# Preparing the last layer's weights later, and turning x by element-wise transfers in a five-layer recurrent network

### Which function is being tuned?

```python
# B, IN, H, OUT, L = (2048 rows, 256, 256, 128, 5); ALPHA = 0.5; steps = 30
x_emb = x @ W_in.T + b_in
Wsc = Ws * scales[:, None, None]
h0 = jnp.zeros((L, x.shape[0], H), x.dtype)
def step(h, _):
    pre = jnp.concatenate([x_emb[None], h[:-1]], axis=0)
    tgt = jnp.tanh(jnp.einsum('lbi,loi->lbo', pre, Wsc) + bs[:, None, :])
    h_new = (1.0 - ALPHA) * h + ALPHA * tgt
    return (h_new, None)
h_final, _ = jax.lax.scan(step, h0, None, length=steps)
return h_final[-1] @ W_head.T + b_head
```

### What does the change do?

Layer 4's weights are scaled on GpSimd before the factors; TensorE turns them after layer 2's second product, and ScalarE and VectorE split them a wave later. For chunks 1 to 3, SyncE's queue writes x with its columns on the partitions into a new tile `x_cols`, by six transfers in which every element of 4 bytes is by itself; TensorE's transposes of those chunks go, and chunk 1's input product moves from wave 2 to wave 22. The bias product moves into chunk 0's input product. In the first two steps of each layer the low passes of both halves come after all high ones, and a layer's first step makes its high part straight from the tanh, ahead of the sum.

```diff
@@ -245,10 +248,13 @@
             def load_matrix(l):
                 sp.dma_start(w_rows[:, l], Ws[l].rearrange("(b p) i -> p b i", p=P)).then_inc(w_rows_in[l], 16)
 
-            def load_x(c):
-                if c > 0:
-                    sp.wait_ge(xT_mm, c)
-                sp.dma_start(x_rows[:], x[c * CH:(c + 1) * CH, :].rearrange("(n p) i -> p n i", p=P)).then_inc(x_in, 16)
+            def load_x():
+                sp.dma_start(x_rows[:], x[0:CH, :].rearrange("(n p) i -> p n i", p=P)).then_inc(x_in, 16)
+
+            def load_columns(c):
+                for k in range(HB):
+                    sp.dma_start(x_cols[:, c - 1, k, :], x[c * CH:(c + 1) * CH, k * P:(k + 1) * P].rearrange("n p -> p n"),
+                                 allow_slow_non_contiguous=True).then_inc(x_cols_in[c], 16)
...
-            load_x(0)
+            load_x()
...
-            load_x(1)
+            for c in range(1, NCH):
+                load_columns(c)
             for c in range(NCH):
-                if c + 2 < NCH:
-                    load_x(c + 2)
                 store_y(c)
             sp.wait_ge(y_stored, 16 * NCH)
...
-            row_guards(4)
+            scale_rows(4)
             pool.wait_ge(row_pow_done, 2)
             nc.gpsimd.tensor_scalar(flat(col_back[:, 2:L, :]), flat(row_pow[:, 2:L, :].bitcast(f32)),
                                     HALF * HALF / G_UP, None, ALU.mult).then_inc(back_done, 1)
             layer_factors(LEAST)
-            scale_rows(4)
             for p in range(LEAST + 1, TOP + 1):
...
             def product_t0(c):
                 pe.wait_ge(xT_hi_done if c == 0 else xT_done, c + 1)
@@ -372,6 +385,7 @@
                     for o in range(HB):
                         passes_hi(ps[:, bank + o, :], a_hi, a_lo, xT_hi, o, k, True)
                     if c == 0 and k == 0:
+                        product_bias()
                         transpose_matrix(1)
...
                 if i == 0:
-                    transpose_x(0)
...
+                    transpose_x()
...
-                for o in range(HB):
+                def high_passes(o):
                     if n == 0 and Z_BANK[l] + o == COL_BANK:
                         pe.wait_ge(col_y, len(COLUMNS))
                     if n > 0 and w not in FOLD:
                         pe.wait_ge(tanh_done[l], HB * (n - 1) + o + 1)
                     for k in range(HB):
                         passes_hi(ps[:, Z_BANK[l] + o, :], w_hi[:, l], w_lo[:, l], t_hi[l - 1][:, parity], o, k, w == 0)
+
+                def low_passes(o):
                     if o == 0:
                         pe.wait_ge(split_done[l - 1], splits_until(l - 1, m))
                     for k in range(HB):
                         last = pass_lo(ps[:, Z_BANK[l] + o, :], w_hi[:, l], t_lo[l - 1][:, parity], o, k)
                     last.then_inc(mm_done[l], 1)
+
+                for o in range(HB):
+                    high_passes(o)
+                    if n >= LOW_LAST:
+                        low_passes(o)
+                if n < LOW_LAST:
+                    for o in range(HB):
+                        low_passes(o)
...
                     n = s - (l - 2)
                     if (s, l) == (0, 2):
                         first_product()
-                        transpose_matrix(4)
                     elif 0 <= n < TOTAL and not (l == 2 and i == WAVES1):
                         layer(l, n)
                     if (s, l) == (1, 2):
+                        transpose_matrix(4)
+                    elif (s, l) == (1, 3):
                         shared_columns(1)
-                        pe.wait_ge(u_done, HB)
-                        transpose_x(1)
-                    elif (s, l) == (1, 3):
+                    elif (s, l) == (2, 2):
                         shared_columns(2)
                     elif (s, l) == (2, 3):
                         shared_columns(3)
-                        product_t0(1)
                 if s == HEADT_AT:
                     transpose_head()
                 if 0 < c < NCH and i == HEAD_AT:
@@ -505,9 +520,7 @@
                         pe.wait_ge(head_back_done, 1)
                     head(c - 1)
                 if c + 1 < NCH:
-                    if c > 0 and i == WAVES - AHEAD:
-                        transpose_x(c + 1)
-                    elif c > 0 and i == WAVES - AHEAD + 2:
+                    if i == WAVES - AHEAD + 2:
                         product_t0(c + 1)
                     elif i == WAVES - AHEAD + 4:
                         product_u(c + 1)
...
             def x_high():
                 return nc.scalar.copy(flat(xT_hi[:]), flat(ps[:, SETUP_BANK:SETUP_BANK + HB, :])).then_inc(xT_hi_done, 1)
+
+            def x_high_of_columns(c):
+                act.wait_ge(x_cols_in[c], 16 * HB)
+                act.wait_ge(t0_mm, HB * c)
+                nc.scalar.copy(flat(xT_hi[:]), flat(x_cols[:, c - 1])).then_inc(xT_hi_done, 1)
...
@@ -620,33 +638,30 @@
                         weight_high(3)
                     elif s == 1 and l == 1:
                         high_part(1)
-                        weight_high(4)
                         act.wait_ge(back_done, 2)
                     elif s == 1 and l == 2:
                         tanh_columns(0)
                     elif s == 2 and l == 1:
-                        act.wait_ge(xT_mm, 2)
-                        x_high()
+                        weight_high(4)
+                        high_part(2)
+                        act.wait_ge(back_done, BACKS)
+                    elif s == 2 and l == 2:
                         tanh_columns(1)
-                        act.wait_ge(back_done, BACKS)
                     elif s == 2 and l == 3:
                         tanh_columns(2)
                     elif s == 3 and l == 3:
                         tanh_columns(3)
                     if l == 2 and i == FROM_PSUM - 1 and s < TOTAL:
                         keep_u(c)
-                    if l == 2 and s > HI_ON_DVE and 0 < i < WAVES1 and s < TOTAL:
+                    if l == 2 and s > HI_ON_DVE + 1 and 0 < i < WAVES1 and s < TOTAL:
                         high_part(s)
...
-                if s == 3:
-                    target0(1)
-                if 0 < c and c + 1 < NCH:
+                if c + 1 < NCH:
                     if i == WAVES - AHEAD + 1:
-                        act.wait_ge(xT_mm, c + 2)
-                        x_high()
+                        x_high_of_columns(c + 1)
                     elif i == WAVES - AHEAD + 3:
                         target0(c + 1)
...
+            def x_low_of_columns(c):
+                dve.wait_ge(xT_hi_done, c + 1)
+                nc.vector.tensor_tensor(flat(xT_lo[:]), flat(x_cols[:, c - 1]), flat(xT_hi[:]).bitcast(f32),
                                         ALU.subtract).then_inc(xT_done, 1)
...
             weight_low(2)
             row_maxima(4)
+            row_guards(4)
+            row_ups(4)
...
@@ -784,11 +806,14 @@
                 for o in range(HB):
                     t = tgt[1][:, 0, o, :]
                     dve.wait_ge(tanh_done[1], o + 1)
+                    nc.vector.tensor_scalar(t_hi[1][:, 0, o, :], t, h_col[:, 0, o:o + 1], T_UP[0], ALU.add,
+                                            ALU.mult).then_inc(first_hi, 1)
+                row_powers(2, 4)
+                for o in range(HB):
+                    dve.wait_ge(first_hi, o + 1)
+                    t = tgt[1][:, 0, o, :]
                     nc.vector.tensor_scalar(t, t, h_col[:, 0, o:o + 1], None, ALU.add).then_inc(first_add, 1)
                     dve.wait_ge(first_add, o + 1)
-                    nc.vector.tensor_scalar(t_hi[1][:, 0, o, :], t, T_UP[0], None, ALU.mult).then_inc(first_hi, 1)
-                for o in range(HB):
-                    dve.wait_ge(first_hi, o + 1)
                     nc.vector.scalar_tensor_tensor(out=t_lo[1][:, 0, o, :], in0=tgt[1][:, 0, o, :], scalar=T_UP[0],
                                                    in1=t_hi[1][:, 0, o, :], op0=ALU.mult,
                                                    op1=ALU.subtract).then_inc(first_lo, 1)
...
                         dve.wait_ge(tanh_done[l], HB * m + o + 1)
+                        last = nc.vector.tensor_scalar(t_hi[l][:, parity, o, :], t[:, o, :], h_col[:, l - 1, o:o + 1],
+                                                       T_UP[0], ALU.add, ALU.mult)
+                    last.then_inc(hi_part[l], 1)
+                    dve.wait_ge(hi_part[l], splits_until(l, m))
+                    for o in range(HB):
                         last = nc.vector.tensor_scalar(t[:, o, :], t[:, o, :], h_col[:, l - 1, o:o + 1], None, ALU.add)
                     last.then_inc(first_done, 1)
                     dve.wait_ge(first_done, (n // WAVES) * (LAST - 1) + l - 1)
-                if high_here:
+                if high_here and w > 0:
                     nc.vector.tensor_scalar(t_hi[l][:, parity], t, T_UP[w], None, ALU.mult).then_inc(hi_part[l], 1)
...
```

(36 more changed lines are left out.)

### What does the profiler show before the change?

How to read it: one execution, slowest core, us unless ns; L and a number is a source line. 1 busy time by engine, 2 the same in 40 slices (tenths; PEclk the granted TensorE clock), 3 DMA queues, 4 the chain that set the end, 5 groups by cost and what they waited for, 6 DMA issues and landing times.

```text
span 857.0 us, 11071 instructions
## 1 busy us (share of the span) xinstructions
PE 843.2 (98%) x4047; PEld 394.7 (46%) x4047; DVE 675.8 (79%) x754; ACT 722.6 (84%) x996; POOL 9.7 (1%) x29
## 2 busy tenths in 40 slices
PE   8899999999999999999999999999999999999996
PEld 6444444444444444444444444444444444444443
DVE  6698778777897877777888878778798878778876
ACT  4589989898888989989798898989878898898984
POOL 2100000000000000000000000000000000000000
PEclk9999999999999999999999999999999999999998
DMA  4000000000000000000000000000000000000000
GB/s 133 26 1 0 1 2 1 1 0 1 1 1 13 1 0 1 1 1 25 1 1 1 13 2 1 0 1 1 1 1 0 11 3 1 1 1 0 1 1 13
DMA packets 6365, 5.63 MB, mean 7 GB/s; under 512 B 412, under 2 KB 6312, under 8 KB 6312
## 3 DMA queue, kind: packets, MB, share of 16 engines
q1 hardware_dynamic: 6144, 4.92, 1.8%
q10 hardware_dynamic: 168, 0.01, 0.0%
HBM read 3.88 MB, written 1.05 MB: 6 GB/s over the span
## 4 chain that ended last, share of the span: by engine, by line
PE 97%; DVE 1%; issue 1%; ACT 1%; POOL 0%; POOLq 0%; DVEq 0%; ACTq 0%
PE ps L223 32%; PE ps L230 31%; PE ps L225 31%; PE ps L477 1%; PE ps L362 0%; PE ps L396 0%; ACT tgt L593 0%; POOL wn_rows L284 0%; PE ps L405 0%; PE ps L336 0%; DVE g L852 0%; ACT t L530 0%; DVE t_lo L815 0%; DVE g L841 0%; DVE t_lo L685 0%
## 5 line engine op out<-in xcount | busy, mean ns | idle before, releaser
L593 ACT ACTIVATE tgt<-ps,bias,back 128x512 f32<-128x512 f32 x616 | 462.0, 776 | 98.0 <-PE ps L230 96.4
L815 DVE SCALAR_TENSOR_TENSOR t_lo<-tgt,t_hi 128x1024 f16<-128x1024 f32 x307 | 376.1, 1225 | 155.6 <-ACT t_hi L611 148.2
L223 PE MATMUL ps<-t_hi,w_hi 128*128 128x512 f16 x1248 | 473.8, 380 | 2.7 <-ACT tgt L593 1.4
L225 PE MATMUL ps<-t_hi,w_lo 128*128 128x512 f16 x1248 | 473.7, 380 | 0.0
L230 PE MATMUL ps<-t_lo,w_hi 128*128 128x512 f16 x1248 | 371.0, 379 | 0.3 <-DVE t_lo L815 0.3
L223 PEld LDWEIGHTS ps<-t_hi,w_hi 128*128 128x128 f16 x1248 | 122.3, 98 | 150.3 <-issue 4.0
L230 PEld LDWEIGHTS ps<-t_lo,w_hi 128*128 128x128 f16 x1248 | 122.1, 98 | 148.4 <-DVE t_lo L815 0.8
L225 PEld LDWEIGHTS ps<-t_hi,w_lo 128*128 128x128 f16 x1248 | 122.2, 98 | 146.0 <-issue 0.8
L813 DVE TENSOR_SCALAR t_hi<-tgt 128x1024 f16<-128x1024 f32 x211 | 144.8, 686 | 2.0 <-ACT tgt L593 1.7
L593 ACT ACTIVATE tgt<-u_sb,bias 128x512 f32<-128x512 f32 x184 | 121.7, 711 | 0.0
L841 DVE SCALAR_TENSOR_TENSOR g<-tgt,g 128x1024 f32<-128x1024 f32 x99 | 120.6, 1218 | 0.6 <-ACT tgt L593 0.6
(11 more groups left out here) (91 smaller groups left out, 153.0 us busy)
## 6 DMA issues: line engine op xcount, KB each, us to landing
x_rows<-in_r_x_dram SPq DMA_DIRECT2D x4, 512.0 KB, 3.6
w_rows<-in_L_rec_Ws_dram SPq DMA_DIRECT2D x5, 256.0 KB, 5.6
out_dram<-y_sb SPq DMA_DIRECT2D x4, 256.0 KB, 2.2
w_in_rows<-in_L_rec_W_in_dram SPq DMA_DIRECT2D x1, 256.0 KB, 4.3
head_rows<-in_L_rec_W_head_dram SPq DMA_DIRECT2D x1, 128.0 KB, 5.5
b_head_all<-in_L_rec_b_head_dram SPq DMA_DIRECT2D x1, 64.0 KB, 5.2
w_scale<-in_L_rec_scales_dram ACTq DMA_DIRECT2D x1, 2.5 KB, 3.4
bias_rows<-in_L_rec_b_in_dram ACTq DMA_DIRECT2D x1, 1.0 KB
```

What stands on the lines that cost most here:

```text
L223: nc.tensor.matmul(out, weights_hi[:, k, cols], moving_hi[:, k, :], start=(start and k == 0), stop=False, skip_group_check=True)
L225: nc.tensor.matmul(out, weights_lo[:, k, cols], moving_hi[:, k, :], start=False, stop=False, skip_group_check=True)
L593: nc.scalar.activation(tgt[l][:, parity, o, :], source, ACT.Tanh, bias=bias[:, 1 + l, o:o + 1], scale=scale).then_inc(tanh_done[l], 1)
L815: nc.vector.scalar_tensor_tensor(out=t_lo[l][:, parity], in0=t, scalar=T_UP[w], in1=t_hi[l][:, parity], op0=ALU.mult, op1=ALU.subtract).th ...
```

### What were the times without the change?

| what | value |
|---|---|
| time, median of 3 runs | 858.89 us (858.81 to 859.0) |
| the profiled execution's own time | 858.79 us |
| its span in the trace | 857.0 us |
| TensorE (PE) busy | 843.2 us, 98% |
| ScalarE (ACT) busy | 722.6 us, 84% |
| VectorE (DVE) busy | 675.8 us, 79% |
| GpSimd (POOL) busy | 9.7 us, 1% |
| the chain that ended last | PE 97% |
| TensorE busy from 20 to 25 us | 2.13 of 5.00 us |
| TensorE busy from 25 to 30 us | 4.45 of 5.00 us, mean granted clock 0.66 |
| TensorE busy from 30 to 40 us | 9.35 of 10.00 us |
| TensorE busy from 70 to 200 us | 130.00 of 130.00 us |

### Faster or slower?

Faster: a run takes 0.81% less time than it did.

The changed kernel takes 852.66 us (median of five, 852.11 to 854.43) against 859.0 us (median of five, 858.81 to 861.47). The ratio is 0.9919, interval 0.9907 to 0.9932, so the change saves 0.8%, 6.3 us between the medians.

A forecast was written before the change was run, and what follows sets the result against it. TensorE was taken to bound the kernel, busy for all 130.00 us from 70 to 200 us, with its idle time in the start. Sum: 858.9 - 4 - 3.3 = 851.6 us, range 849.3 to 856.5 us.

The forecast's parts named there:

- About 3 us of waits and most of 1.7 us of half clock go; less 1 us of new waits, net 4 us.: Start, layer 2's second product: moving layer 4's weight preparation away removes TensorE's waits and slow matmuls; net 4 us saved.
- About 1 us of new waits.: Pipeline's first waves: chunk 1's input product no longer fills them, so about 1 us of the gain is taken back.
- Three sets of transposes at 1.1 us, 3.3 us.: TensorE: 24 transposes of x go, 1.1 us for each set of eight, 3.3 us saved.
- The transfers of x by single elements are hidden, at 10.3 ns per element.: SyncE's queue: all three chunks take 253 us at 10.3 ns per element; up to some 22 ns is hidden; weakest step.
- The way to the other side: SyncE's transfers: at 30 ns per element chunk 3 lands near 742 us, engines wait, about 984 us; chance of slower 0.20.

The follow-up runs named there:

- chunk 1's product early: Changed kernel, but chunk 1's x is loaded by rows, turned by TensorE in wave 1 and multiplied in wave 2, as before the change; 852.77 us.
- layer 4 prepared early: Changed kernel, but layer 4's weights are prepared as before, rows scaled after the first factors, turn between layer 2's first and second product; 858.02 us.
- TensorE turning x: Changed kernel, but x of chunks 1 to 3 comes in by rows and TensorE turns it in wave 20 of the chunk before; 856.14 us.

### Why was the prediction right, and where its terms were off?

The kernel took 852.66 us where 851.6 was forecast, in the range of 849.3 to 856.5. The main cause of the gain is that the preparation of layer 4's weights left the place between layer 2's first and second product. With that preparation alone put back, the kernel took 858.02 us, and the fill of the pipeline (the stretch from layer 1's first product to ScalarE's first folding copy) grew from 51.11 to 56.21 us. The second cause is the three sets of transposes of x that TensorE no longer makes. With them put back alone it took 856.14 us, and each chunk in the steady part 207.00 us and not 206.12.

- **About 3 us of waits and most of 1.7 us of half clock go; less 1 us of new waits, net 4 us.** Right in mechanism, and 4.27 us were measured net of the work that moved. The nearness is in part luck of rounding: the forecast's own terms, 1.98 + 1.45 - 0.8 = 2.6 us of waits and 1.7 us of clock less 1 us, give 3.3 us. In the traces TensorE's idle time in the fill went from 4.70 to 2.38 us, 2.32 us less with the new waits counted, and the half clock had cost 1.64 us. The granted clock was 0.66 from 25 to 30 us before, where 1.98 and 1.45 us of idle time came ahead of the slow matmuls, and 1.00 after. With TensorE's turn and the copies put back early but GpSimd's rows scaled early the fill was 2.55 us longer than changed, 1.69 us of it half clock; with the rows late as well, another 2.55 us. The Trainium skill (TensorE: Matmul & The Clock Gate, "Wait — 56ns, not 53.3ns?") has matmuls of 512 columns start 426.7 ns apart at 1.2 GHz and 215.7 ns at 2.4 GHz. The traces agree, with 0.43 us and 0.22 us.
- **About 1 us of new waits.** Right in kind and nearly in size. With chunk 1's input product and transposes back in the start, 3.62 us of work made the fill only 2.94 us longer, so they had filled 0.68 us. The new orders of the low passes and of the first sums were not priced; with them undone the fill was 0.33 us shorter, so they belong to this loss. Together: 5.10 - 0.68 - 0.33 = 4.09 us, against 4.27 us between before and after; 0.18 us is not assigned.
- **Three sets of transposes at 1.1 us, 3.3 us.** This term was mis-sized. The 1.1 us was the busy time of a group of eight, which includes the last transpose's pipelined end. TensorE's next matmul starts 0.87 us after the group's start, and a steady chunk became 0.86 us shorter. With the sets put back it became 0.88 us longer. Three sets are 2.6 us, 0.7 us less than forecast.
- **The transfers of x by single elements are hidden, at 10.3 ns per element.** The conclusion is right, but the nearness of the price is luck. The 10.3 ns was the mean time of one of 168 small packets. By the same measure (packet times over 16 engines, divided by the packets) an element took 16.7 ns. Packets overlapped, 1.74 at a time, which the forecast did not know, and so one went through every 9.54 ns. Even at 16.7 ns an engine's 24,576 elements would take some 410 us. The last landed at 247.5 us, and the last chunk is wanted only at 594.8. With each transfer made twice, the steady chunk stayed at 206.12 us. The way to the other side, 30 ns per element, did not come about.
- **The bias product's move, left out of the sum.** Before, it stood where TensorE would otherwise have waited for ScalarE's copy of x. After, TensorE waits 0.24 us there and the bias product comes in later. From the second product of the input weights to layer 1's first product it took 14.28 - 8.21 = 6.07 us before and 17.20 - 10.68 = 6.52 us after, and 6.51 to 6.65 us in the six experiments, which all have the move. The 0.45 us is read from the traces alone; that the move causes it was not tried by itself.

The terms as measured are 4.27 + 2.6 - 0.45 = 6.4 us, and the medians differ by 6.3 us. The quick executions of both kernels (858.8 and 852.1) differ by 6.7 us. The start and the end of a run, which differ between executions of one kernel, hide a few tenths.

### What carries over to other kernels?

Where one engine is never idle, read what a group costs from the start of the instruction behind it and not from its busy time, whose last part overlaps. Before a preparation step is put between two steps of the critical engine, look at the other engines' lists as well: here half the cost came with a copy that stood ahead of a tanh on ScalarE and itself waited for TensorE. Count the slow matmuls behind the idle time too: they cost 1.69 us, where the extra wait was 0.87 us. Slow element-wise transfers cost no time when the DMA engines idle and the deadline is far. Work out the landing from the rate at which elements go through, and not from the time of one packet, and compare it with the first reader.

### What did the runs show of the hardware?

Elements of 4 bytes, gathered at a stride of 1,024 bytes, went through each DMA engine at one per 9.54 ns for some 240 us on end, and for some 475 us when made twice. A packet took 16.7 ns in the mean, with 1.74 in work at a time, against 10.3 ns for the 168 small ones of ScalarE's queue. Neither the fill nor a steady chunk changed by more than 0.01 us when the transfers were doubled.

The first 11 us of the same instructions are not of one length. In the changed kernel's profiled execution the first weights arrived 0.48 us after TensorE's warm-up matmuls had ended. Its timeline (start us, duration us):

```profile
5.36 1.11 PE L340 MATMUL ps<-ident,w_rows 128*128 128x128 f32 x4 [0.48 <-DMA w_rows<-in_L_rec_Ws_dram]
...
7.32 2.08 PE L419 MATMUL ps<-w_full,w_in_rows 128*128 128x256 f32 x4 [0.63 <-ACT w_full L567]
```

Before the change, and with chunk 1's product early, the profile shows no such wait, and the same four matmuls of the second line took 1.13 us. The timeline with chunk 1's product early:

```profile
4.99 0.66 PE L342 MATMUL ps<-ident,w_rows 128*128 128x128 f32 x4
...
6.49 1.13 PE L421 MATMUL ps<-w_full,w_in_rows 128*128 128x256 f32 x4 [0.28 <-ACT w_full L572]
```

The 2.08 us is near twice the 1.13 us, though the printed granted clock of those stretches is 1.00. With layer 4 prepared early a wait of 0.27 us was followed by quick matmuls, and with TensorE turning x one of 0.15 us by slow ones (2.08 us), so the wait alone does not decide it; what does stays open. Among the seven kernels whose first instructions are alike the front ranges from 14.97 to 17.20 us, which is the size of the gap between the groups of executions. The two profiled executions with the late fronts (16.92 and 17.20 us) are also the ones in the higher groups of their kernels.

The last matmuls vary too. After the final 0.94 us of idle time the head's matmuls started 0.11 us apart before the change (mean granted clock 0.58 from 851 to 854 us) and 0.06 us apart after it (1.00 from 846.5 to 849.5 us). This is 0.5 us of the two spans' difference and belongs to neither kernel: with TensorE turning x the spacing was 0.11 us, with chunk 1's product early 0.06 us.
